# Shared down steps ahead of the routed up steps, with their subtractions on GpSimd, in a mixture-of-experts kernel

## The diff under test

Where the shared down steps stand, and who subtracts for them.

- TensorE runs both shared down steps directly behind the shared up steps, ahead of the first routed up step (it ran down step 0, up step 2, down step 1).
- The low parts of both shared hidden values are computed on GpSimd, with a semaphore of their own (`shared_lo_ready`), in GpSimd's order ahead of the first routed expert's w1 and w3 remainders. VectorE computed them before.
- VectorE forms hidden 1 (`shared(1)`) ahead of the computation of `order` instead of behind it.
- ScalarE takes the high parts of hidden 0 and hidden 1 both ahead of the first routed expert's w1 and w3, and takes the first one behind the second silu.
- TensorE turns the logits two passes later (pass 1 of the next half), and counts and transposes `chosen` two passes later.
- TensorE's waits for `chosen_t_ready` and `ordering` move behind down step 0.

```diff
             w13_low(0, 0, first_in)
             w2_low(0, 0, first_in)
+            for n in range(GROUPS):
+                shared_low(n)          # pool: wait hid_hi_ready n + 1; hid_lo[n] = hidden[n] - hid_hi[n]; inc shared_lo_ready
             w13_low(1, 1, routed_in(expert_of(pool, 1)))
...
             act.activation(silu[0][:], a_ps[0][:], ACT.Silu).then_inc(silu_ready, 1)
-            high_step(0, 0)
             act.wait_ge(ab_ready, 3)
             act.activation(silu[1][:], a_ps[1][:], ACT.Silu).then_inc(silu_ready, 1)
+            high_step(0, 0)
+            high_step(1, 1)
             act.wait_ge(routed_loaded, 32)
             w13_high(1, routed_in(expert_of(act, 1)))
-            high_step(1, 1)
...
-                                  ALU.subtract).then_inc(hid_lo_ready, 1)
+                                  ALU.subtract).then_inc(hid_lo_ready, 3 if n == 2 else 1)
...
             dve.tensor_copy(chosen_t[:], chosen_ps).then_inc(chosen_t_ready, 1)
+            shared(1)
             dve.wait_ge(ordering, 2)
...
-            low_step(0, 0)
             dve.tensor_scalar(used[:], key_sorted[:], KEY_BASE + 8.0, None, ALU.is_ge).then_inc(ordering, 1)
...
             dve.tensor_copy(pairs[:], count8[:, 0:1]).then_inc(order_ready, 1)
-            shared(1)
-            low_step(1, 1)
...
-                        pe.wait_ge(hid_lo_ready, done)
+                        pe.wait_ge(shared_lo_ready if first else hid_lo_ready, done)
...
-            up_half(0, 0, 0, 0, ahead={1: last_gate_pass, 5: turn_logits})
-            up_half(0, 0, 0, 1)
+            up_half(0, 0, 0, 0, ahead={1: last_gate_pass})
+            up_half(0, 0, 0, 1, ahead={1: turn_logits})
             up_half(0, 1, 0, 0)
...
-            up_half(0, 1, 0, 1, ahead={2: count_tokens, 3: turn_chosen})
+            up_half(0, 1, 0, 1, ahead={4: count_tokens, 5: turn_chosen})
+            down_step(0, 1, 0, 0, first=True)
             pe.wait_ge(chosen_t_ready, 1)
             pe.wait_ge(ordering, 2)
-            down_step(0, 1, 0, 0, first=True)
-            pe.wait_ge(hidden_ready, 1)
-            up_step(1, 2, 1)
-            down_step(0, 2, 1, 0, first=True)
-            pe.wait_ge(hidden_ready, 2)
+            down_step(0, 2, 1, 0, first=True)
+            pe.wait_ge(hidden_ready, 2)
+            up_step(1, 2, 1)
             up_step(1, 3, 1)
```

More of the change, by code:

```diff
@@ L188, in adaln_ffn_kernel @@
         hid_lo_ready = sem("hid_lo_ready")
+        shared_lo_ready = sem("shared_lo_ready")
         summed = [sem(f"summed{m}") for m in range(KT)]
@@ L317, in pair, with shared_low @@
                 w2_low(turn + 1, 0, routed_in(then))
+            def shared_low(n):
+                pool.wait_ge(hid_hi_ready, n + 1)
+                pool.tensor_tensor(hid_lo[n][:], hidden[n][:], hid_hi[n][:].bitcast(F32),
+                                   ALU.subtract).then_inc(shared_lo_ready, 1)
             w13_low(0, 0, first_in)
             w2_low(0, 0, first_in)
+            for n in range(GROUPS):
+                shared_low(n)
             w13_low(1, 1, routed_in(expert_of(pool, 1)))
```

## The computation

```python
w = weights[conditions]
xf = jnp.einsum('bct,bcd->bdt', x, w).reshape(-1, 256)
scores = jax.nn.sigmoid(xf @ gate_w.T)
_, sel = jax.lax.top_k(scores + expert_bias[None, :], 2)
top_scores = jnp.take_along_axis(scores, sel, axis=1)
flat_exp = sel.reshape(-1)
order = jnp.argsort(flat_exp, stable=True)
sorted_exp, tok_idx = flat_exp[order], order // 2
rin = xf[tok_idx] * top_scores.reshape(-1)[order][:, None]
for e in range(8):
    m = (sorted_exp == e)[:, None]
    h = silu(rin @ w1[e].T) * (rin @ w3[e].T)
    out_sorted = out_sorted + m * (h @ w2[e].T)
routed = zeros.at[tok_idx].add(out_sorted)
shared = silu(xf @ sw1.T) * (xf @ sw3.T) @ sw2.T
return x + (routed + shared).reshape(x.shape)
```

## The kernel as it stood

| | us |
|---|---|
| median of 3 executions | 64.22 |
| lowest, highest | 62.68, 64.51 |
| the profiled execution's own time | 62.72 |
| its span in the profile | 60.9 |
| TensorE busy | 53.3 (87%) |
| VectorE busy | 37.8 (62%) |
| ScalarE busy | 26.9 (44%) |
| GpSimd busy | 16.3 (27%) |
| TensorE's share of the chain that ended last | 80% |

### Profiler output for the unedited kernel

One profiled execution on the slowest core, in us unless ns is written; L12 is line 12 of the kernel. 1 busy time (PEld: TensorE's weight loads), 2 busy tenths in 40 slices (PEclk: granted clock), 3 DMA queues, 4 the chain that ended last, 5 costly groups with the idle time before them and its releaser, 6 DMA issues.

```text
span 60.9 us, 877 instructions
## 1 busy us (share of the span) xinstructions
PE 53.3 (87%) x244; PEld 40.6 (67%) x244; DVE 37.8 (62%) x84; ACT 26.9 (44%) x55; POOL 16.3 (27%) x31
## 2 busy tenths in 40 slices
PE   2996069999999999999999999999999999999500
PEld 0331069986885657878878888887878878787200
DVE  3700444750598868629999998596592883974400
ACT  5400168793581570007734836428434346418300
POOL 2184000444000045000970195004900066400000
PEclk9999999999999999999999999999999999999999
DMA  0499099999998010386046820000000000000872
GB/s 0 103 253 390 30 330 331 339 371 428 428 406 371 27 22 0 124 289 276 5 169 188 247 89 0 0 0 0 5 0 11 0 11 0 0 0 0 336 280 73
DMA packets 2582, 9.03 MB, mean 148 GB/s; under 512 B 432, under 2 KB 752, under 8 KB 2192
## 3 DMA queue, kind: packets, MB, share of 16 engines
q1 hardware_dynamic: 2384, 8.57, 38.9%
q10 hardware_dynamic: 144, 0.26, 1.2%
q0 software_dynamic: 48, 0.13, 0.5%
HBM read 7.88 MB, written 1.08 MB: 147 GB/s over the span
## 4 chain that ended last, share of the span: by engine, by line
PE 80%; DMA 9%; DVE 1%; issue 1%; ACT 1%; DVEq 1%; POOL 0%; ACTq 0%
PE a_ps L621 23%; PE out_ps L644 23%; PE b_ps L621 23%; PE out_ps L583 6%; DMA cond_rows<-cond_w,row_sb 6%; DMA index_sb<-index 3%; PE a_ps L593 2%; PE b_ps L593 2%; PE out_ps L655 1%; ACT cond_diag L355 1%; DVE cond_turned L426 1%; DVE result L568 1%; DVEq L68 1%; PE out_ps L665 0%; POOL row_sb L282 0%
## 5 line engine op out<-in xcount | busy, mean ns | idle before, releaser
L303 POOL TENSOR_TENSOR w_lo<-w_in,w_hi 128x256 fp32r<-128x256 f32 x10 | 8.3, 851 | 25.2 <-ACT w_hi L330 25.2
L347 ACT CAST hid_hi<-hidden 128x512 fp32r<-128x512 f32 x10 | 6.2, 622 | 10.0 <-DVE hidden L547 8.5
L342 ACT ACTIVATE silu<-sa 128x512 f32<-128x512 f32 x8 | 5.1, 632 | 10.1 <-DVE sa L540 10.1
L491 DVE TENSOR_TENSOR hid_lo<-hidden,hid_hi 128x512 fp32r<-128x512 f32 x10 | 7.6, 760 | 2.2 <-ACT hid_hi L347 2.1
L540 DVE TENSOR_TENSOR sa<-a_ps,scale 128x512 f32<-128x512 f32 x8 | 5.5, 687 | 5.2 <-PE a_ps L621 3.5
L621 PE MATMUL a_ps<-xt_hi,w_hi 128*128 128x512 f32 x20 | 7.9, 397 | 0.1
L644 PE MATMUL out_ps<-hid_hi,w_hi 128*128 128x512 f32 x20 | 8.0, 398 | 0.0
L644 PE MATMUL out_ps<-hid_hi,w_lo 128*128 128x512 f32 x20 | 7.9, 396 | 0.0
L621 PE MATMUL b_ps<-xt_hi,w_hi 128*128 128x512 f32 x20 | 7.9, 396 | 0.0
L621 PE MATMUL b_ps<-xt_lo,w_hi 128*128 128x512 f32 x20 | 7.9, 396 | 0.0
L621 PE MATMUL a_ps<-xt_lo,w_hi 128*128 128x512 f32 x20 | 7.8, 391 | 0.0
(11 more groups left out here) (87 smaller groups left out, 71.9 us busy)
## 6 DMA issues: line engine op xcount, KB each, us to landing
w_in<-weights SPq DMA_DIRECT2D x2, 1536.0 KB, 9.6
scale<-scratch SPq DMA_DIRECT2D x3, 512.0 KB, 4.4
x_in<-x SPq DMA_DIRECT2D x2, 512.0 KB, 4.4
residual_sb<-residual SPq DMA_DIRECT2D x1, 1024.0 KB, 13.2
scale<-scratch SPq DMA_DIRECT2D x2, 256.0 KB, 3.4
out<-result SPq DMA_DIRECT2D x2, 256.0 KB, 2.4
first_in<-first SPq DMA_DIRECT2D x1, 396.0 KB, 3.0
out<-result ACTq DMA_DIRECT2D x1, 256.0 KB, 2.4
```

Of the source, the lines that this page charges most:

```text
L303: pool.tensor_tensor(w13_lo[slot][:, part], source[:, part], w13_hi[slot][:, part].bitcast(F32), ALU.subtract).then_inc(w13_lo_ready, 1)
L342: act.activation(silu[k % 2][:], sa[k % 2][:], ACT.Silu).then_inc(silu_ready, 1)
L347: act.copy(hid_hi[k % HBUFS][:], hidden[k % 2][:]).then_inc(hid_hi_ready, 1)
L491: dve.tensor_tensor(hid_lo[k % HBUFS][:], hidden[k % 2][:], hid_hi[k % HBUFS][:].bitcast(F32), ALU.subtract).then_inc(hid_lo_ready, 1)
```

## On the chip

Slower: a run takes 2.5% more time than it did.

| | before | after |
|---|---|---|
| median, us | 63.54 (10 executions) | 64.35 (10 executions) |
| lowest, us | 62.66 | 64.09 |
| ratio, 95% interval | | 1.0246 [1.0211, 1.0281] |
| the profiled execution's own time, us | 62.72 | 64.52 |
| its span, us | 60.9 | 62.7 |

The change makes the kernel 2.5% slower, about 1.5 us. The medians lie closer together than the ratio says because some executions of each kernel were disturbed; the ratio leaves these out.

A forecast was written before the change was run, and what follows sets the result against it. TensorE was taken to bound the kernel before and after the change. Terms 0.4 + 0.55 + 0.25 - 0.7, called about 0.4 us more on TensorE, less a little slack, led to 64.5 us, range 63.0 to 65.3.

The forecast's parts named there:

- 0.4 + 0.55 + 0.25 - 0.7: On TensorE: waits for hidden 0's high part, first remainder and second remainder, less 0.7 us for waits removed.
- The order comes 0.85 us later, which the weights can bear.: Routing on VectorE: order ready 0.85 us later, bearable because the weights' high parts come 0.95 us behind the order.
- A gap of 0.3 us ahead of the logits' transposes and one of 0.15 us for `served` go away.: On TensorE: the change removes about 0.3 us of wait before the logits' transposes and about 0.15 us for `served`.
- the forecast's gain: On TensorE: some 0.7 us from removing the waits for logits' transposes, `served` and first routed up step, if nothing new appears.
- The wait ahead of the first routed up step (0.52 us on the load side) goes away.: On TensorE: with the down steps in between, the routed weights' first high part comes in time, removing 0.52 us load-side wait.
- TensorE waits 0.4 us for the first high part and 0.55 us for the first remainder.: At down step 0: TensorE waits 0.4 us for hidden 0's high part, then another 0.55 us at pass 4 for GpSimd's remainder.
- The second remainder holds TensorE for 0.1 to 0.4 us (0.25 in the sum).: At down step 1, pass 4, due at 23.5: GpSimd's remainder comes near 23.6 to 23.9, a 0.1 to 0.4 us wait.
- What TensorE loses ahead of the first routed steps is carried to the end.: On TensorE: passes run almost without a gap from 13 us, so earlier wins or losses last to the end.
- The way to the other side: GpSimd runs slow, every remainder is late, 65.7 us.: GpSimd's second and routed remainders take 1.19 us per 256 columns beside busy VectorE, holding TensorE 1.5 us in all: 65.7 us.

## Afterwards

### Why the time came near the forecast, and the mechanism did not

The forecast was 64.5 us, range 63.0 to 65.3, with 0.8 on a change within 2%. The time is 64.35 us and inside, but the kernel is 2.5% slower than before, which had a chance of 0.12. The time fits partly by luck: the forecast's terms (0.4 + 0.55 + 0.25 - 0.7) add up to 0.5 us, though it says about 0.4; it stood 0.3 us above a median of 64.22 us from three executions, and ten executions put that kernel at 63.54 us. Against the loss of some 1.5 us, the forecast's 0.3 to 0.5 us were too small by a factor of three or more.

**The main cause.** GpSimd's two subtractions (128 x 512, 1.29 us each, two operands in SBUF) hold VectorE while it computes the order of the experts. `key` (eight numbers, two SBUF inputs) takes 0.79 us instead of 0.14 and ends with GpSimd's first subtraction; `order` (eight numbers, a tensor-scalar operation) takes 1.10 us instead of 0.16 and ends with the second. The order is ready 1.6 us later for that alone. Behind it hangs the first routed expert's high part, and TensorE, which had the weights too late by a little before, now waits 0.65 us (1.06 us on its load side) ahead of the first routed up step. The proof is a pair of kernels that differ only in GpSimd's two subtractions, with TensorE waiting for neither and reading the high part of the hidden values again in place of the low part: with them the ratio to the kernel before is 1.0236, without them 0.998.

The Trainium skill ("SBUF — State Buffer", section "Who interferes with whom") says that VectorE and GpSimd share a port pair, that whoever issues first keeps it for the whole instruction, and that a VectorE instruction with two SBUF inputs contends with a GpSimd instruction that reads SBUF, as can a tensor-scalar operation. The trace agrees: `key` and `order` end with GpSimd's instructions. By the same section of the Trainium skill a VectorE instruction with at most one SBUF input, outside its two-port modes, does not contend with GpSimd. The trace agrees here too: MAX8 (one SBUF input, 0.16 us) and hidden 1 (its second input in PSUM, 0.69 us, as before) run beside the same subtractions unhindered. The runs show the hold and what ends it; that it is a port is the Trainium skill's explanation, and no run here separates it from another shared part.

Point by point:

- *The order comes 0.85 us later, which the weights can bear.* This is the step that failed. The order came 2.84 us later in the profile (23.51 against 20.67 us): 1.25 us for the later start of `key` (0.18 of it from the gather, the rest from the routing two passes later and hidden 1 ahead of it), and 1.59 us of holds in two instructions. The forecast priced GpSimd's instructions by their own length only, and not by what they do to the neighbour that runs beside them. The part without the holds was bearable, as forecast: with GpSimd's two subtractions left out, the order came 1.6 us earlier than in the changed kernel, still over 1 us later than before, and TensorE did not wait for the weights. The kernel before already had such a row: VectorE's subtraction, which takes 0.67 us alone, took 1.17 us where it began beside GpSimd's two weight remainders (they end at 23.63 us):

```profile
20.59 0.67 DVE L491 TENSOR_TENSOR hid_lo<-hidden,hid_hi 128x512 fp32r<-128x512 f32 x1
...
22.20 1.43 POOL L303 TENSOR_TENSOR w_lo<-w_in,w_hi 128x256 fp32r<-128x256 f32 x2 [7.81 <-ACT w_hi L330]
...
23.01 1.17 DVE L491 TENSOR_TENSOR hid_lo<-hidden,hid_hi 128x512 fp32r<-128x512 f32 x1 [0.69 <-ACT hid_hi L347]
```

- *A gap of 0.3 us ahead of the logits' transposes and one of 0.15 us for `served` go away.* They did not. The same 0.35 us of idle load side stands ahead of both small groups in the kernel after. It was no wait for data: in the kernel after, the logits were there at 14.81 us and the idle stretch begins at 15.13, and `served` was there at 19.29 and the stretch begins at 19.35. It goes with these two groups at both places; why, no run shows. So the forecast's gain was too large by some 0.45 us.
- *The wait ahead of the first routed up step (0.52 us on the load side) goes away.* It doubled to 1.06 us, for the main cause. Without the two subtractions it was gone, as forecast.
- *TensorE waits 0.4 us for the first high part and 0.55 us for the first remainder.* The first was 0.48 us on the load side, the second 0.55 us; counted from where the pass was due to where it started, they cost 0.35 us (20.94 instead of 20.59) and 0.29 us (22.23 instead of 21.94). GpSimd's 512 columns took 1.29 us, where 1.5 were estimated. But the second wait was no added cost: with TensorE waiting for neither remainder, it came back whole in the wait for the weights (1.03 us of idle matmul instead of 0.65, ratio 1.0236 against 1.0246).
- *The second remainder holds TensorE for 0.1 to 0.4 us (0.25 in the sum).* It cost nothing: it was there at 23.49 us, and its pass started on time at 23.73, 0.23 us behind the one before.
- *What TensorE loses ahead of the first routed steps is carried to the end.* It was. In the profile another 0.3 us came on top at the second routed expert's up step: the late order also delays the load of the routing weights of the first routed expert (issued at 25.08 instead of 23.86 us), their first use on VectorE is at 28.91 instead of 27.06 us, and ScalarE gets to the second routed expert's high parts at 30.17 instead of 28.32 us. The later issue explains 1.2 us of these 1.85; the rest is a load that took longer from issue to first use (3.83 instead of 3.20 us). In the kernel in which TensorE waits for neither remainder the order was as late, the load took 3.44 us, and the 0.3 us were not lost. So the late order uses up the slack there, and whether it costs more hangs on the load.
- *The way to the other side: GpSimd runs slow, every remainder is late, 65.7 us.* GpSimd's subtractions took 1.29 us each, less than estimated; it was VectorE that was held.

**Where each part stands.** With the subtractions back on VectorE the kernel took 1.01 of the time before: no hold, but VectorE's first remainder came at 22.4 us, behind the order, and TensorE waited 0.47 us for it. With the subtractions on GpSimd and the routing's matmuls back at their old passes it took 1.0022: the order was computed in the half microsecond between GpSimd's two instructions. There the first hidden value's high part, and with it GpSimd's first subtraction, came 0.6 us earlier, while `key` started only 0.1 us earlier. So neither the new order of down and up steps nor GpSimd's subtractions alone explain the loss; it takes the subtractions, and `key` and `order` falling into them. That the gap was hit by 0.1 us makes that kernel a fragile one. Two things were not tried: subtractions in halves on GpSimd, and an order computed by instructions that are not held.

### What to carry to other kernels

Before work goes from VectorE to GpSimd, look at what VectorE does in those microseconds. Here an instruction on eight numbers lasted until GpSimd's instruction ended if it read two operands in SBUF or was the tensor-scalar operation `order`. So keep short, critical VectorE chains out of GpSimd's long instructions, or use forms that ran beside them here (MAX8, a tensor-reduce, a cast of one number, a product with one input in PSUM). A wait that TensorE shows need not be a cost: take it away and see whether the next wait grows by as much. An idle stretch that sits ahead of the same small group wherever it is placed, though its data are there, is not won by moving the group.

### What the runs showed of the hardware that was not expected

- A VectorE instruction of 1 x 8 took 1.10 us, seven times its 0.16 us, beside one GpSimd instruction of 128 x 512; one held partway (0.33 us) was free as soon as GpSimd's instruction ended. A tensor-reduce and a cast of one number, 0.14 us each, ran beside GpSimd's 1.29 us without a hold.
- With 0.04 us between GpSimd's two instructions, `key` ended with the first (22.18 us), MAX8 came next, and `order`, due at 22.41, found the second under way (from 22.21) and was held until 23.51. With half a microsecond between the same two instructions, MAX8, `order` and `used` all ran in the gap.
- Ahead of the 16-row transposes and of the one-column count, TensorE's load side idles 0.35 us, in both kernels and at both places, with the data there before the stretch begins in the kernel after.
